# Earlier expert weights, small operations moved, attention blocks on three engines, and a contiguous folding operand

### Which function is being tuned?

```python
# layer 1: query (4, 512, 128), 8 heads of 16 channels
q, k, v = split(query @ W_qkv.T + b_qkv)             # 8 heads each
qq, kq, vq = (t / norm(t) * exp(1j * phases) for t in (q, k, v))
for depth in range(3):                               # _entangle, for q and k
    ctrl = abs(s1) ** 2                              # s1, s2: heads 0..6 and 1..7
    rot = cos_t * s2 + sin_t * exp(1j * phi) * conj(s2)
    state = concat([ctrl * rot + (1 - ctrl) * s2, state[:, :, -1:]])
coh = exp(1j * angle(sum(vq, heads)))
for c in range(4):                                   # circuits
    ratio = 0.5 + 0.3 * sin(quantum_weights[c, 0, 0])
    pattern = einsum('bsid,bsjd->bsij', conj(sqrt(ratio) * q_ent), sqrt(1 - ratio) * k_ent)
    amps = sqrt(softmax(abs(pattern) ** 2 * SCALING) + 1e-12)   # heads against heads, per token
    co = einsum('bsij,bsjd->bsid', amps, vq) * coh
    final += sup_w[c] * clip(abs(co), 1e-6, 1) * exp(1j * angle(co))
x = layernorm(query + real(final) @ W_out.T + b_out)
# layer 2: h = x + attention(layernorm(x)); y = h + moe(layernorm(h)), 8 experts, top 2
# result: layernorm(x + y)
```

### What was edited?

The transfers of the experts' weights are issued when the first half of the states is normalised, ahead of V's store. The factor `fold` and the coefficients `a_c` are computed behind VectorE's blocks instead of between the steps. Of the four quarters of `Qblk`, VectorE copies two, ScalarE one and GpSimd one (before: two and two), and the last swapped copy goes from VectorE to ScalarE. `Vblk`, the weighted results and `mag` and `sgn` have the channel d outermost, so that the weights of a folding matmul are contiguous; magnitudes, clipping and signs go by tile, not by pair. Three blocks of warming matmuls are cut: 10 to 6, 4 to 0 and 4 to 2.

```diff
-        Vblk = sb("Vblk", [P, NT, ROWS_Y, COLS_X, QD])
+        Vblk = sb("Vblk", [P, NT, ROWS_Y, QD, COLS_X])
-        mag, sgn, ampT, Vc, sqs = within(probs, (TILES, ROWS_Y, COLS_X, QD), (TILES, ROWS_Y, COLS_X, QD),
+        mag, sgn, ampT, Vc, sqs = within(probs, (QD, TILES, BLK), (QD, TILES, BLK),
...
-        WARM = (7, 0, 10, 4, 3, 2, 7, 0, 6, 12, 0, 4)
+        WARM = (7, 0, 6, 0, 3, 2, 7, 0, 6, 12, 0, 2)
...
+            sp.wait_ge(s_r, 1)
+            n = N_EXP // 2
+            for k in range(2):
+                sp.dma_start(w1[:, n * k:n * (k + 1), :], a["w1"][:, n * k:n * (k + 1), :]).then_inc(d_w1[k], 16)
+                sp.dma_start(w2[:, n * k:n * (k + 1)], a["w2"][:, n * k:n * (k + 1)]).then_inc(d_w2[k], 16)
+
             sp.wait_ge(s_vsign, 1)
             sp.dma_start(v_scratch.rearrange("q j p d -> p q j d"),
                          vb[:].rearrange("p q (j d) -> p q j d", d=QD)).then_inc(s_vst, 16)
...
-            n = N_EXP // 2
-            for k in range(2):
-                sp.dma_start(w1[:, n * k:n * (k + 1), :], a["w1"][:, n * k:n * (k + 1), :]).then_inc(d_w1[k], 16)
-                sp.dma_start(w2[:, n * k:n * (k + 1)], a["w2"][:, n * k:n * (k + 1)]).then_inc(d_w2[k], 16)
...
-            pool.wait_ge(s_state, STEPS)
+            for c in range(N_CHUNK):
+                pool.wait_ge(s_state, STEPS - N_CHUNK + c + 1)
+                r = slice(BLK * 3, BLK * 4)
+                nc.gpsimd.tensor_scalar(Qblk[r, GATES[c], 3, :], U3[r, 0, GATES[c], :], 1.0, None, ALU.mult).then_inc(s_blocks_pool, 1)
+                pool.wait_ge(s_blocks_pool, c + 1)
             then(nc.gpsimd.memset(v_b[:], 0.0))
...
-                ins = nc.gpsimd.tensor_scalar(Vblk[:, :, :, x].rearrange("p q y d -> p (q y) d"),
-                                              Vc[:].rearrange("p q y d -> p (q y) d"), xmask[:, x:x + 1], None, ALU.mult)
+                ins = nc.gpsimd.tensor_scalar(Vblk[:, :, :, :, x].rearrange("p q y d -> p (q y d)"),
+                                              Vc[:].rearrange("p q y d -> p (q y d)"), xmask[:, x:x + 1], None, ALU.mult)
...
                 for d in range(QD):
                     mm = nc.tensor.matmul(ps[2 * BLK * pair:2 * BLK * (pair + 1), ROW_BANK, d::QD],
-                                          sgn[:, PAIRS_OF_TILES[pair], :, :, d].rearrange("p g y x -> p (g y x)"), fold[:],
+                                          sgn[:, d, PAIRS_OF_TILES[pair]].rearrange("p g n -> p (g n)"), fold[:],
                                           start=True, stop=True)
-                if pair == 0:
-                    warm(WARM[3], 6)
...
-                for q in range(NT // 2):
-                    r = slice(BLK * q, BLK * (q + 1))
-                    ins = nc.scalar.activation(Qblk[r, GATES[c], q, :], U3[r, 0, GATES[c], :], ACT.Copy)
-                ins.then_inc(s_blocks, 1)
+                r = slice(BLK * 2, BLK * 3)
+                nc.scalar.activation(Qblk[r, GATES[c], 2, :], U3[r, 0, GATES[c], :], ACT.Copy).then_inc(s_blocks, 1)
...
+            swapped_copy(3)
             blocks(N_CHUNK - 1)
...
-                for q in range(NT // 2, NT):
+                for q in range(2):
                     r = slice(BLK * q, BLK * (q + 1))
                     ins = nc.vector.tensor_copy(Qblk[r, GATES[c], q, :], U3[r, 0, GATES[c], :])
...
-            for step in range(6):
+            for step in range(STEPS):
                 new_state(step)
-
-
+                if step >= STEPS - N_CHUNK + 1:
+                    blocks(step - (STEPS - N_CHUNK) - 1)
+            blocks(N_CHUNK - 1)
+
+            then(nc.vector.tensor_scalar(a_c[:], trig[:, A_WEIGHT:A_WEIGHT + CIRCUITS], 0.3, 0.5, ALU.mult, ALU.add))
...
-            dve.wait_ge(s_swapped_ps, N_CHUNK)
-            nc.vector.tensor_copy(U3[:, 2, SWAPPED_HEADS[N_CHUNK - 1], :], swapped_bank(N_CHUNK - 1)).then_inc(s_swapped_dve, 1)
...
             for n in range(len(AV_PIECES)):
-                clipped(n)
-                signed(n)
+                tiles = range(TILES)[PAIRS_OF_TILES[AV_PIECES[n][1]]]
+                for tile in tiles:
+                    clipped(n, tile)
+                for tile in tiles:
+                    signed(n, tile)
```

More of the change, by code:

```diff
@@ L211, in two_layers @@
             s_v_ps s_vb s_vsq s_vss s_vinv s_vn s_vsign s_vst s_v s_ctrl0 s_warm s_top_block""")
-        (s_spin0, s_spin, s_turned, s_level, s_square, s_factor, s_state, s_top, s_top_last, s_swapped_ps, s_swapped,
-         s_swapped_dve) = sems(
-            "s_spin0 s_spin s_turned s_level s_square s_factor s_state s_top s_top_last s_swapped_ps s_swapped s_swapped_dve")
+        (s_spin0, s_spin, s_turned, s_level, s_square, s_factor, s_state, s_top, s_top_last, s_swapped_ps, s_swapped) = sems(
+            "s_spin0 s_spin s_turned s_level s_square s_factor s_state s_top s_top_last s_swapped_ps s_swapped")
         (s_scores, s_sqs, s_expin, s_exp, s_prob, s_log, s_root, s_ampT, s_av, s_abs, s_mag, s_sgn, s_fold, s_wout, s_vspread,
-         s_blocks, s_blocks_dve, s_rows_ps, s_rows, s_cols_ps, s_cols, s_out_ps, s_x0b) = sems(
+         s_blocks, s_blocks_dve, s_blocks_pool, s_rows_ps, s_rows, s_cols_ps, s_cols, s_out_ps, s_x0b) = sems(
             """s_scores s_sqs s_expin s_exp s_prob s_log s_root s_ampT s_av s_abs s_mag s_sgn s_fold s_wout s_vspread
-            s_blocks s_blocks_dve s_rows_ps s_rows s_cols_ps s_cols s_out_ps s_x0b""")
+            s_blocks s_blocks_dve s_blocks_pool s_rows_ps s_rows s_cols_ps s_cols s_out_ps s_x0b""")
         s_y0, s_stats, s_var1, s_rstd1, s_rstd2, s_xn, s_ln = sems("s_y0 s_stats s_var1 s_rstd1 s_rstd2 s_xn s_ln")
@@ L267, in av_bank, with av_out, piece_of @@
             return 4 * (1 - h) + tile
[L269 to L275, removed]
+        def av_out(h, tile):
+            return ps[:, av_bank(h, tile), 0:ROWS_Y // 2 * VBLK].rearrange("p (d n) -> p d n", d=QD)
+        def piece_of(t, h, tile):
+            return t[:, :, tile, HALVES[h].start * COLS_X:HALVES[h].stop * COLS_X]
         UP_BANKS, DOWN_BANKS = ((0, 1), (2, 3)), ((4, 5), (6, 7))
@@ L553, in _ @@
                 swapped(c)
-            pe.wait_ge(s_swapped, N_CHUNK - 1)
-            pe.wait_ge(s_swapped_dve, 1)
+            pe.wait_ge(s_swapped, N_CHUNK)
             pe.wait_ge(s_blocks, N_CHUNK)
             pe.wait_ge(s_blocks_dve, N_CHUNK)
+            pe.wait_ge(s_blocks_pool, N_CHUNK)
             pe.wait_ge(s_top_block, NT)
@@ L580, in weighted @@
                             r = slice(BLK * tile, BLK * (tile + 1))
-                            at = (y - HALVES[h].start) * VBLK
-                            mm = nc.tensor.matmul(ps[BLK * q:BLK * (q + 1), av_bank(h, tile), at:at + VBLK],
+                            at = (y - HALVES[h].start) * COLS_X
+                            mm = nc.tensor.matmul(av_out(h, tile)[BLK * q:BLK * (q + 1), :, at:at + COLS_X],
                                                   ampT[r, y, :, :, q].rearrange("r c i -> r (c i)"),
-                                                  Vblk[r, q, y].rearrange("r x d -> r (x d)"), start=True, stop=True)
+                                                  Vblk[r, q, y], start=True, stop=True)
                 mm.then_inc(s_av, 1)
@@ L599, in _ @@
             for pair in range(2):
-                pe.wait_ge(s_sgn, 3 + pair)
+                pe.wait_ge(s_sgn, 2 * (3 + pair))
                 for d in range(QD):
                     mm = nc.tensor.matmul(ps[2 * BLK * pair:2 * BLK * (pair + 1), ROW_BANK, d::QD],
-                                          sgn[:, PAIRS_OF_TILES[pair], :, :, d].rearrange("p g y x -> p (g y x)"), fold[:],
+                                          sgn[:, d, PAIRS_OF_TILES[pair]].rearrange("p g n -> p (g n)"), fold[:],
                                           start=True, stop=True)
-                if pair == 0:
-                    warm(WARM[3], 6)
             mm.then_inc(s_rows_ps, 1)
@@ L952, in magnitudes @@
                 act.wait_ge(s_av, n + 1)
-                nc.scalar.activation(pieces_of(mag, h, pair), av_out(h, pair), ACT.Abs).then_inc(s_abs, 1)
+                for tile in range(TILES)[PAIRS_OF_TILES[pair]]:
+                    nc.scalar.activation(piece_of(mag, h, tile), av_out(h, tile), ACT.Abs).then_inc(s_abs, 1)
             act.wait_ge(s_eps, 3)
@@ L1160, in _ @@
                                     ALU.bitwise_xor).then_inc(s_vsign, 1)
-            for step in range(6):
+            for step in range(STEPS):
                 new_state(step)
+                if step >= STEPS - N_CHUNK + 1:
+                    blocks(step - (STEPS - N_CHUNK) - 1)
+            blocks(N_CHUNK - 1)
+            then(nc.vector.tensor_scalar(a_c[:], trig[:, A_WEIGHT:A_WEIGHT + CIRCUITS], 0.3, 0.5, ALU.mult, ALU.add))
+            then(nc.vector.tensor_scalar(rest_c[:], a_c[:], -1.0, 1.0, ALU.mult, ALU.add))
+            then(nc.vector.scalar_tensor_tensor(out=a_c[:], in0=a_c[:], scalar=float(QD) ** -0.5, in1=rest_c[:],
```

(13 more changed lines are left out.)

### What did one profiled run look like?

One profiled execution on the slowest core, in us unless ns is written; L12 is line 12 of the kernel. 1 busy time (PEld: TensorE's weight loads), 2 busy tenths in 40 slices (PEclk: granted clock), 3 DMA queues, 4 the chain that ended last, 5 costly groups with the idle time before them and its releaser, 6 DMA issues.

```text
span 178.8 us, 3901 instructions; the slowest of 8 cores (175.5 to 178.8 us)
## 1 busy us (share of the span) xinstructions
PE 138.8 (78%) x1323; PEld 92.8 (52%) x1331; DVE 84.2 (47%) x190; ACT 83.9 (47%) x172; POOL 43.8 (24%) x67
## 2 busy tenths in 40 slices
PE   5563889958256985999698068999985899999980
PEld 1350877634156365675463023344332379899980
DVE  1659762764814655004287337677413245222143
ACT  0192457637505564011545128778860266533433
POOL 8073289930697000000501201222100100000000
PEclk9978699987955597556999759999999699999999
DMA  4820004589950000000022530000000000000000
GB/s 141 193 72 0 5 7 54 81 253 312 338 215 4 4 4 4 0 0 2 2 69 69 149 115 33 4 0 0 4 0 0 0 5 0 2 0 4 0 0 29
DMA packets 8763, 9.70 MB, mean 54 GB/s; under 512 B 4593, under 2 KB 7417, under 8 KB 8233
## 3 DMA queue, kind: packets, MB, share of 16 engines
q1 hardware_dynamic: 8601, 9.34, 18.5%
q10 hardware_dynamic: 144, 0.13, 0.3%
HBM read 8.48 MB, written 0.98 MB: 53 GB/s over the span
## 4 chain that ended last, share of the span: by engine, by line
PE 52%; DVE 11%; issue 11%; DMA 8%; ACT 7%; POOL 7%; SPq 1%; ACTq 1%; DVEq 1%; POOLq 0%
PE ps L827 8%; PE ps L467 7%; PE ps L808 7%; PE ps L680 5%; PE ps L692 5%; PE ps L602 4%; POOL Vblk L433 4%; DMA Qs<-q_scratch 3%; PE ps L655 3%; PE ps L513 3%; PE ps L533 3%; DMA early_sb<-early 2%; DMA k_scratch<-U 2%; PE ps L582 2%; DVE Z L1140 2%
## 5 line engine op out<-in xcount | busy, mean ns | idle before, releaser
L1297 DVE TENSOR_REDUCE neg_max<-ps 128x2 f32<-128x1024 f32 x16 | 19.2, 1222 | 10.5 <-PE ps L655 9.7
L1025 ACT ACTIVATE probs<-ps 128x512 f32<-128x512 f32 x32 | 18.4, 596 | 10.5 <-PE ps L680 9.7
L467 PE MATMUL ps<-idle 128*128 128x512 bf16 x50 | 19.1, 539 | 3.8 <-DVE idle L1063 1.9
L1045 ACT ACTIVATE Z<-ps,late_sb 128x256 f32<-128x256 f32 x32 | 13.1, 474 | 10.4 <-PE ps L808 10.3
L827 PE MATMUL ps<-w_sb,Z 128*128 128x128 f32 x128 | 15.6, 277 | 0.5 <-ACT Z L1045 0.5
L827 PEld LDWEIGHTS ps<-w_sb,Z 128*128 128x128 f32 x128 | 15.2, 192 | 1.2 <-issue 0.9
L808 PE MATMUL ps<-M,w_sb 128*128 128x256 f32 x64 | 15.1, 381 | 0.0
L655 PE MATMUL ps<-states,Qs 128*128 128x512 bf16 x29 | 9.8, 413 | 6.2 <-DMA Qs<-q_scratch 5.3
L680 PE MATMUL ps<-Qs,states 128*128 128x256 bf16 x64 | 12.4, 286 | 1.3 <-ACT Qs L1014 0.8
L1391 DVE SCALAR_TENSOR_TENSOR sq<-ps,weight,sq 128x128 f32<-128x128 f32 x16 | 5.5, 350 | 15.3 <-PE ps L827 15.1
L808 PEld LDWEIGHTS ps<-M,w_sb 128*128 128x128 f32 x64 | 11.7, 191 | 1.3
(11 more groups left out here) (209 smaller groups left out, 247.9 us busy)
## 6 DMA issues: line engine op xcount, KB each, us to landing
w_sb<-w SPq DMA_DIRECT2D x4, 1024.0 KB, 11.9
Z<-row_of SPq DMA_DIRECT2D x1, 864.0 KB, 7.2
states<-k_scratch SPq DMA_DIRECT2D x3, 288.0 KB
Qs<-q_scratch SPq DMA_DIRECT2D x3, 144.0 KB
k_scratch<-U SPq DMA_DIRECT2D x3, 128.0 KB
xT_sb<-xT SPq DMA_DIRECT2D x1, 256.0 KB, 3.6
x<-x_rows SPq DMA_DIRECT2D x1, 256.0 KB, 5.9
v_scratch<-vb SPq DMA_DIRECT2D x1, 256.0 KB, 4.9
```

The source lines that it names most:

```text
L467: nc.tensor.matmul(ps[:, bank, :], idle[:, 0:P], idle[:], start=True, stop=True)
L1025: nc.scalar.activation(probs[:, g % 2, k, j:j + 2, :].rearrange("p j t -> p (j t)"), ps[:, TILE_BANKS[k % 2], :], ACT.Exp).then_inc(s_prob ...
L1045: nc.scalar.activation(hidden[:, x % 2, f, :], ps[:, bank, c:c + OWN], ACT.Gelu_apprx_tanh, bias=late[:, n:n + 1]).then_inc(s_gelu, 1)
L1297: nc.vector.tensor_reduce(neg_max[:, p % 2, j * NQ:(j + 1) * NQ], ps[:, 2 * (u % 2):2 * (u % 2) + 2, :], AX, ALU.max, negate=True).then_in ...
```

### How fast was the old version?

| what | value |
|---|---|
| median of 3 runs | 180.94 us |
| the profiled execution's own time | 180.36 us |
| its span on the slowest core | 178.8 us |
| span of the 8 cores | 175.5 to 178.8 us |
| busy: TensorE matmul, VectorE, ScalarE, GpSimd | 138.8, 84.2, 83.9, 43.8 us |
| shares of the chain that ended last | PE 52%, DVE 11%, issue 11%, DMA 8%, ACT 7%, POOL 7% |
| DMA moved | 9.70 MB |

### What was expected?

The prediction took a chain through all engines, not transfers, to bound the end where the change acts. Its terms, 2.2 + 1.0 + 1.5 + 0.5 + 1.8 + 0.7 - 0.4 = 7.3 us, led from 180.94 to 173.6 us, range 170.0 to 177.5.

### What happened to the run time?

Faster: a run takes 3.7% less time than it did.

The changed kernel takes 174.29 us, the median of 4 runs (173.13 to 175.25), against 181.09 us for the kernel before on the same chip: a ratio of 0.9628, with a 95% interval of 0.9587 to 0.9668, or 6.8 us less. The profiled execution took 173.13 us, with a span of 171.6 us on its slowest core (169.8 to 171.6 us over the 8 cores), against 178.8 us before. In some executions the cores of one die show a lower granted clock and the time is some per cent longer; the ratio above and the times of the experiments leave those out.

A forecast was written before the change was run, and what follows sets the result against it.

The forecast's parts named there:

- The entangling steps: First term: moving small VectorE operations behind the blocks frees the state product from GpSimd's memset, 2.2 us, plus 1 us from TensorE's clock.
- the second part: In the entangling steps: without a hole in TensorE's work its clock should stay high, another 1 us.
- Transfers do not set the end, and the early weights cost nothing: An engine chain sets the end; early weights delay V's store behind 4 MB, but Vblk starts much later: no cost.
- The blocks: Second term, before the scores: half the copies and the swapped copy on ScalarE start scores about 1.5 us sooner.
- the first step: The entangling steps: a small VectorE operation and GpSimd's memset get in each other's way, holding the state product; 2.2 us.
- the second: The blocks: VectorE's copies take 2.67 us beside GpSimd's memset; fewer copies start the scores about 1.5 us sooner.
- The fillers and the folding: Third term, warming matmuls cut: 0.5 us for one block, 1.8 inside the folding; contiguous folding weights 0.7 (0 to 1.8).
- The shorter filler ahead of the weighting: Warming matmuls that ended after their data were ready; the second half's softmax releases what follows, so only 0.5 us.
- What was counted against it: Eight magnitude pieces for four, and a clock that may stay low longer: a loss of 0.4 us.
- The way to slower: GpSimd's strided Vblk writing doubles from 6.63 us, weighting waits some 6 us: about 182 us; slower given 0.03.

### Why was the prediction right, and which steps of it missed?

**The total.** The forecast was 173.6 us, from 170.0 to 177.5; the kernel takes 174.29 us, 6.8 us less than before where 7.3 were summed. The main cause of the gain is a pair, with a third part beside it. Small VectorE operations no longer stand between the entangling steps, where a GpSimd memset held them and the state product behind them; and the expert weights no longer arrive during the scores, where their transfers delayed the fetch of the instructions that TensorE needed for the second half. Put back alone, the small operations cost 3.4 us (177.7 us), and the weights 2.8 us (177.1 us). Four warming matmuls (a filler) inside the folding, put back alone, cost 3.0 us (177.3 us). The three add up to 9.2 us, more than 6.8: each was measured with the others in place (in the old kernel, moving the memset alone gained only 0.9 us), and the weighting stretch gives 2.0 us back. That the total came within 0.7 us of the forecast is in part luck: a gain from the weights and 0.8 us behind the folding, which no term had, stand against blocks that gave 1.1 us less and a weighting that lost 1.6 us more than was counted.

**The entangling steps: right.** It was said that a 3.05 us operation beside GpSimd's 3.51 us memset held the state product, and that moving it gains 2.2 us, and another 1 us through TensorE's clock. The product takes 0.69 us beside the same memset, and the last state ends 3.7 us sooner. From the sixth product's end to the held one's it took 4.09 us (33.21 to 37.30) and now takes 1.29 (33.47 to 34.76), a gain of 2.8; from there to the last state it took 8.47 us and now takes 7.30, a gain of 1.2; the first six steps lose 0.3. The granted clock bears out the second part: TensorE stood idle for 2.0 us before 37.7 us, its clock fell to 0.50 (the 1.2 GHz level) from 39 to 42 us, and in the changed kernel it has no such hole and stays at 1.00 (2.4 GHz). With the small operations put back, 3.06 and 2.85 us return; with the memset moved away from them in the old kernel, they take 0.30 and 0.69 us. So it is the meeting of the two, and neither the small operation's own length nor the transfers.

Not every small operation is held. In the kernel before, whose memset runs from 33.75 to 37.26 us, this one passes unhindered:

```profile
33.91 0.16 DVE L1169 TENSOR_REDUCE sup_of<-sup_of 128x1 f32<-128x4 f32 x1
```

This reduction took 0.16 us beside the memset on every core, and so did a RECIPROCAL of one column and a TENSOR_TENSOR of four where they fell into it. Those held are TENSOR_SCALAR operations and, beside the next memset, COPY; in the old kernel the two held TENSOR_SCALAR operations, which show 3.05 and 2.25 us, end with the memset. The Trainium skill, page "SBUF — State Buffer", section "SBUF: two separate sides", says that VectorE in a two-port mode and GpSimd take a shared pair of ports as an exclusive lock for the whole instruction, and that transfers cannot slow the engines. The rows agree: the product, which reads one operand from PSUM (TensorE's result memory), runs beside the memset unhindered, and the one-source operation on SBUF does not. In which mode VectorE ran no row shows.

**"Transfers do not set the end, and the early weights cost nothing": they cost nothing, but the step failed by giving them no gain.** This is the largest miss. TensorE's idle time between the halves of the scores, 2.09 us before, was in the trace and was not read against the transfers, whose bulk ended at about 51.7 us, with the second half at 54.03. With the scores moved forward and the weights left behind V, the gap grows to 4.77 us and the second half starts at 52.94. With the memset alone moved in the old kernel, the scores start 2.1 us sooner, their second half 0.6 us later, and the kernel gains 0.9 us (180.2 us). In the changed kernel the bulk is over by 47 us and the gap is 0.94 us. With the weights late, taking 0.86 MB more out of the stretch moves the second half's start forward by 1.1 us. Had the weights stayed, the forecast sum would have been about 3 us too good.

What TensorE waits for in the gap is its own instructions. No wait on an engine is named, but the traces also hold each DMA packet. TensorE issued 128 pairs of tiny matmuls and weight loads at 21 ns a pair, and the gap stands at the same place of the program, behind the 128th pair, in all 64 core traces (8 cores of 8 kernels). In each of them one packet of 16384 bytes on an instruction queue (q8 of the profile) starts after the first half of the scores has begun, and the second half starts 1.26 to 1.60 us after that packet has landed, whether the gap is 0.66 or 5.17 us long. The packet starts 0.98 us behind the first half's start in the changed kernel's slowest core and 4.81 us behind it with the weights late: these 3.8 us are the whole difference between the gaps of 0.94 and 4.77 us. The two longer idle times inside the changed kernel's weighting (1.44 and 1.90 us, no releaser named) end 1.4 us after such a packet too. Which engine q8 feeds the profile does not name, and no run took the fetches themselves away; that the bulk transfers hold the packet back is shown by the runs that moved them. The Trainium skill, page "Runtime: NRT & Kernel Launch", section "Instruction fetch mechanics", describes a sequencer that refills its instruction memory in blocks over a DMA queue of its own, mostly hidden. The blocks agree with the packets; gaps of 0.94 to 4.78 us are not hidden, and here the measurement decides.

**The blocks: mis-sized.** Half the copies and no swapped copy were to start the scores 1.5 us sooner after the last state; it was 0.4 (3.50 to 3.10 us). Two things were wrong. VectorE has as many copies as before, two of the four quarters; the quarter that moved to GpSimd was ScalarE's, so only the swapped copy of 0.29 us was saved. And the four copies still took 2.82 us, since GpSimd's next memset, 1.81 us long, ran beside them: the very collision of the first step was not carried over to the second, though its row was in the old trace. With that memset behind the copies they take 1.15 us and the scores start after 1.88 us. That run also shows that the gain would have led nowhere: the instruction packet starts only at 46.79 us, as the 0.86 MB of `row_of` have come in, and the second half of the scores starts 6.84 us after the last state, against 6.69.

**The fillers and the folding: 2.5 us forecast for the folding (1.8 and 0.7), 2.6 measured, but wrongly divided.** The filler is worth 2.4 us in the trace (8.99 against 6.63 us with it put back) and the contiguous operand 0.2 (6.81 us with the old layout). The shorter filler ahead of the weighting was counted at 0.5 us, and the stretch from the last score to the first weighting is 0.56 us shorter; that it is this filler's doing no run shows.

**What was counted against it: far too small.** For smaller magnitude pieces and a clock that stays low, 0.4 us were counted. From the first weighting to the folding 2.0 us are lost (7.05 to 9.02). The weighting's 256 matmuls ran at a granted clock of 0.90 to 0.95 before and of 0.50 after, and take 4.9 us for 3.9:

```profile
62.00:66.00 4.00, 3.42 (x177) 2.57 (x182) 2.21 (x4) 2.40 (x4) 0.00 (x0) 0.90 0.00 0
66.00:70.00 4.00, 2.08 (x104) 1.87 (x100) 2.25 (x5) 1.17 (x3) 0.00 (x0) 0.95 0.02 4
```

```profile
56.00:60.00 4.00, 2.20 (x128) 1.99 (x128) 1.93 (x3) 1.57 (x4) 0.10 (x1) 0.50 0.01 4
60.00:64.00 4.00, 3.10 (x127) 1.88 (x121) 3.67 (x13) 1.85 (x7) 0.00 (x0) 0.50 0.01 4
```

The first fence is the kernel before and the second the changed kernel; the number ahead of the last two is the clock. Before, ten fillers (nine of them in the trace) kept TensorE busy for 4.05 us up to the weighting; after, six for 2.74 us, and 1.14 us of idle time. That the shorter filler causes the low clock is argued from this. On the chain, which goes through the second half's transpose, it costs less than that: from the transpose's end to the folding it took 4.11 us before and 4.47 after. Another part: the second half needed 11.06 us from the start of its scores to its transpose's end before (54.03 to 65.09) and 12.16 after (48.75 to 60.91); that VectorE's work on the first half stands in its way is argued from the timeline. On the other side 0.8 us came back behind the folding, where eight matmuls of the output projection took 1.13 us instead of 1.93, which no term had. The granted clock there is 0.61 over the four microseconds from 72 us and 1.00 over the next four, where before it was 0.50 from 78 to 82 us and then 0.84.

**The way to slower.** It was that GpSimd's writing of Vblk, now strided, doubles in length. It grew by a third, from 6.63 to 8.87 us, and its end at 56.10 us was the last thing that the first weighting waited for, 0.13 us after the transpose's. The folding waited for the second half's weighting, and that for its softmax, as was said of the filler ahead of the weighting.

### What carries over to other kernels?

Look for every VectorE TENSOR_SCALAR or COPY on SBUF, however short, that runs beside a long GpSimd operation, and check each such meeting, not only the one that a change removes: the same kernel had a second, and a cured hold can be worth 0.9 or 3.4 us, depending on the next gate. An idle time of TensorE with no releaser, behind hundreds of tiny matmuls, should be laid over the DMA row: bulk transfers in that stretch delay the fetch of the next instructions. Here moving them under the entangling steps, whose instructions are longer, took 3.8 us off that idle time. When several parts act on one chain, put each back alone: here they cost 3.4, 2.8 and 3.0 us and made 6.8 together.

### What was not expected of the hardware?

- TensorE went on with tiny matmuls only 1.26 to 1.60 us after a 16384-byte instruction packet had landed, and transfers of 270 to 350 GB/s held that packet back: gaps of 4.77 and 4.78 us, against 0.94 us when they had ended a microsecond before the gap.
- A GpSimd operation of 128x512 in f32 takes 2.2 us when its writes are 16 bytes apart, and 1.6 us in the old order (8.87 and 6.54 us for four).
- A VectorE TENSOR_SCALAR on 128x4 elements took 2.00 us beside a memset of 2.17 us, and a TENSOR_REDUCE of as many took 0.16 us beside one of 3.51 us.
- A filler of 1.9 us between two runs of 32 matmuls cost 2.4 us.
